# A ScalarE copy placed behind both exponential groups of a half, with three slots of inverse sums, in a four-layer cross-attention kernel

**Trace summary.** One profiled execution on the slowest core, in us unless ns is written; L12 is line 12 of the kernel. 1 busy time (PEld: TensorE's weight loads), 2 busy tenths in 40 slices (PEclk: granted clock), 3 DMA queues, 4 the chain that ended last, 5 costly groups with the idle time before them and its releaser, 6 DMA issues.

```text
span 384.5 us, 10544 instructions
## 1 busy us (share of the span) xinstructions
PE 364.6 (95%) x3554; PEld 317.5 (83%) x3554; DVE 255.3 (66%) x1401; ACT 280.3 (73%) x1176; POOL 206.0 (54%) x236
## 2 busy tenths in 40 slices
PE   8899999999999999999999999999999999997866
PEld 7787798899999998888878878888999998776645
DVE  2999875547447465875766666667464785887672
ACT  4798998757558566756988889897566866666692
POOL 4897944623224236665776765443333436667661
PEclk9699999999999999999999999999999999999698
DMA  8923000000000000000000000000000000000000
GB/s 245 405 85 157 1 5 0 2 3 3 2 0 3 2 2 1 3 2 0 9 9 9 7 3 3 2 3 2 2 1 2 3 2 3 0 3 1 9 9 14
DMA packets 4739, 9.71 MB, mean 25 GB/s; under 512 B 592, under 2 KB 3152, under 8 KB 4432
## 3 DMA queue, kind: packets, MB, share of 16 engines
q1 hardware_dynamic: 4400, 8.72, 6.4%
q10 hardware_dynamic: 288, 0.33, 0.3%
HBM read 8.53 MB, written 0.52 MB: 24 GB/s over the span
## 4 chain that ended last, share of the span: by engine, by line
PE 80%; DVE 14%; ACT 3%; issue 1%; POOL 1%; DVEq 0%; POOLq 0%
PE pt_ps L811 13%; PE scores_ps L798 9%; DVE probs L592 9%; PE v_ps L861 9%; PE q_ps L765 7%; PE fill_ps L673 7%; PE fill_ps L674 7%; PE fill_ps L675 7%; PE v_ps L843 7%; PE scores_ps L785 6%; PE v_ps L832 4%; ACT probs L468 2%; PE v_ps L883 1%; DVE oT L610 1%; DVE qn_lo L575 1%
## 5 line engine op out<-in xcount | busy, mean ns | idle before, releaser
L468 ACT ACTIVATE probs<-probs,negmax 128x128 f32<-128x128 f32 x512 | 198.7, 392 | 82.7 <-DVE negmax L592 82.6
L361 POOL TENSOR_TENSOR probs<-probs,inv 128x512 f32<-128x512 f32 x128 | 136.6, 1070 | 163.0 <-DVE inv L599 162.6
L468 ACT ACTIVATION_READ_ACCUMULATOR probs<-probs,negmax 128x1 f32 x512 | 97.2, 190 | 0.0
L592 DVE CUSTOM_DVE_ANT_0 probs<-scores_ps,col_bias 128x128 f32<-128x128 f32 x256 | 58.2, 284 | 41.0 <-PE scores_ps L798 41.0
L592 DVE CUSTOM_DVE_ANT_0 probs<-scores_ps,no_bias,inv_rms 128x128 f32<-128x128 f32 x256 | 73.5, 343 | 13.2 <-PE scores_ps L785 12.7
L811 PE MATMUL pt_ps<-smalls,probs 128*128 128x128 f32 x512 | 71.9, 285 | 0.0
L811 PEld LDWEIGHTS pt_ps<-smalls,probs 128*128 128x128 f32 x512 | 56.8, 144 | 14.2 <-issue 12.7
L603 DVE COPY probsT<-pt_ps 128x512 f32<-128x512 f32 x96 | 62.9, 683 | 3.5 <-PE pt_ps L811 1.4
L592 DVE DVE_READ_ACCUMULATOR2_ANT negmax<- 128x1 f32 x512 | 42.3, 83 | 0.0
L673 PE MATMUL fill_ps<-c_hi,w_hi 128*128 128x256 f32 x128 | 38.4, 300 | 0.2 <-DVE w_lo L556 0.2
L798 PE MATMUL scores_ps<-kT,qT 64*128 64x128 f32 x512 | 37.2, 285 | 0.0
(11 more groups left out here) (94 smaller groups left out, 596.4 us busy)
## 6 DMA issues: line engine op xcount, KB each, us to landing
kT<-in_kv_w SPq DMA_DIRECT2D x6, 512.0 KB, 5.1
w_qo<-in_qo_w SPq DMA_DIRECT2D x2, 1024.0 KB, 8.5
v<-in_ctxT SPq DMA_DIRECT2D x4, 256.0 KB, 9.2
v<-in_kv_w SPq DMA_DIRECT2D x2, 512.0 KB, 11.1
outT<-x SPq DMA_DIRECT2D x8, 64.0 KB, 1.6
x<-in_xT SPq DMA_DIRECT2D x1, 384.0 KB, 8.2
oT<-in_narrow_kv ACTq DMA_DIRECT2D x1, 320.0 KB, 3.1
wn<-in_narrow_w SPq DMA_DIRECT2D x2, 128.0 KB, 5.2
```

Source lines behind the costliest of these rows:

```text
L361: nc.gpsimd.tensor_tensor(p4, p4, inv[:, o % 2, side, :].unsqueeze(2).broadcast_to([P, 4, S]), ALU.mult,).then_inc(probs_made[side], 1)
L468: last = nc.scalar.activation(e, e, ACT.Exp, scale=-1.0, bias=negmax[:, o % 2, side, q:q + 1], accum_out=rowsum[:, o % 2, side, q:q + 1])
L592: last = nc.vector.tensor_tensor_reduce(out=probs[:, o % PROBS_RING, side, cols], in0=scores_ps[side][:, cols], in1=bias, scale=scale, sca ...
```

**Old kernel.**

- median of 2 runs: 388.58 us (387.53 to 389.64)
- profiled execution, its own time: 386.25 us
- its span: 384.5 us
- TensorE matmul busy (PE): 364.6 us, 95%
- TensorE weight load (PEld): 317.5 us, 83%
- ScalarE (ACT): 280.3 us, 73%
- VectorE (DVE): 255.3 us, 66%
- GpSimd (POOL): 206.0 us, 54%
- mean granted TensorE clock: 0.978
- the chain that ended last: PE 80%, DVE 14%, ACT 3%

**Reference program.**

```python
def narrow_layer(x, cond, wq, wk, wv, wo, norm_w):     # layers 0 and 3
    xn = rmsnorm(x, norm_w)
    q = (xn @ wq).reshape(B, T, 16, 8); k, v = cond @ wk, cond @ wv   # 4 heads of 8, each used by 4 query heads
    attn = softmax(q k^T / sqrt(8))
    return x + (attn v) @ wo

def wide_layer(x, cond, mask_A, mask_B, Wq, Wk, Wv, Wo, bo, tok_A, tok_B):   # layers 1 and 2
    q, k, v = x @ Wq, cond @ Wk, cond @ Wv             # 16 heads of 64
    logits = q k^T / 8 + col_bias                      # -20 * (1 - mask) on the named key columns
    return softmax(logits) v @ Wo + bo + x

x = narrow_layer(x); x = wide_layer(x); x = wide_layer(x); x = narrow_layer(x)
```

**Change tried.** In a half of ScalarE's program the copy of side 1 of the transposes of a narrow octet (`o - 2`) comes behind the exponentials of both sides of `o`, where it came between them. The ring of inverse sums has three slots where it had two.

```diff
-        inv = sb("inv", [P, 2, 2, 4])
+        inv = sb("inv", [P, 3, 2, 4])
@@ normalise (GpSimd)
-                    p4, p4, inv[:, o % 2, side, :].unsqueeze(2).broadcast_to([P, 4, S]), ALU.mult,
+                    p4, p4, inv[:, o % 3, side, :].unsqueeze(2).broadcast_to([P, 4, S]), ALU.mult,
@@ half (ScalarE)
                 if valid(o):
                     exponentials(o, 0)
+                if valid(o):
+                    exponentials(o, 1)
                 if scalar_copy(o - 2):
                     act.wait_ge(pt_full[1], o - 1)
                     nc.scalar.activation(probsT[:, o % 2, 1, :], pt_ps[1][:], ACT.Copy).then_inc(pt_read[1], 1)
-                if valid(o):
-                    exponentials(o, 1)
                 for name in FILLS.get(o, [])[:1]:
                     fill_out(name)
@@ inverse_sums (VectorE)
-                nc.vector.reciprocal(inv[:, o % 2, side, :], rowsum[:, o % 2, side, :]).then_inc(inv_made[side], 1)
+                nc.vector.reciprocal(inv[:, o % 3, side, :], rowsum[:, o % 2, side, :]).then_inc(inv_made[side], 1)
```

**Outcome.** The kernel now needs 5.0% more time.

The changed kernel takes 406.98 us (median of 11 runs, 405.77 to 407.99) where the kernel before took 387.06 us (10 runs): a ratio of 1.050, 95% interval 1.047 to 1.053, so 19.9 us more. The profiled execution took 407.48 us, its span is 405.7 us.

The account below looks back on a forecast made before the run. TensorE was taken to bound the narrow stages. Late copies (4.5 us at most in the middle, 0.5 to 1 us in the first), less 1 to 2 us gained and some absorption, gave about 2 us more: 390.6 us, range 386.5 to 393.8.

Parts of the forecast that it names:

- That the copy comes late to a bounding TensorE: Middle narrow stage: the copy ends about 1.55 us later, so TensorE's weighted values wait 0.9 us in the half shown.
- How many halves pay: Odd halves with one fill: five in the middle stage, 4.5 us at most; first stage perhaps 0.5 to 1 us more.
- That a wait costs only its own length: Narrow stages: each TensorE wait for the copy was counted at its duration, 0.9 us in the half shown.
- That the last stage hides the delay: Last stage: VectorE's chain bounds there, so the late copy was to cost nothing.
- That 1 to 2 us come back from the earlier exponentials: Narrow halves: second side's exponentials about 0.5 us earlier, shortening waits of VectorE (3.4 us) and TensorE (1.3 us); gain 1 to 2 us.
- That the third slot is free: Ring of inverse sums: the third slot adds no work and removes no wait that shows; no size given.
- gains and absorption: Narrow stages: 1 to 2 us gained from earlier exponentials, and small TensorE waits absorbing some of the loss, unsized.
- The opposite case: Narrow stages: VectorE's and GpSimd's small waits, 4.7 us, disappear and the late copy is absorbed; near 384.5 us, no separate chance.

**Why the prediction was wrong: the wait was right, its price was not.**

**The cause, first.** The change makes ScalarE's copy, which TensorE's next weighted values need, 1.55 us later. A half is one of the pipeline's 64 steps, and the middle stage is the narrow stretch of halves 24 to 39, from about 165 us on. In a narrow even half whose odd half before it lasts only 4.15 us, TensorE had less than 0.5 us to spare, so it now stands for about 1.1 us; and behind four of the six such gaps of the middle stage its granted clock falls to half (1.2 GHz) for 3.4 us, which costs 1.6 us more each time. With the copy late in the odd halves of ScalarE's program alone the kernel took 407.3 us, all of the loss; with it late in the even halves alone 383.9 us, no loss at all (the kernel before ran at 386.0 us beside both). With the gaps filled by matmuls whose result nobody reads it took 399.4 us.

**That the copy comes late to a bounding TensorE: right.** The prediction worked out that TensorE would wait 0.9 us for the copy in one half of the middle stage. The trace after shows waits of 1.10 us there. The 0.2 us agree with the time from the copy's end to the first matmul (211.04 to 211.29), which the sum left out.

**How many halves pay: roughly right.** It forecast that the short odd halves with one projection would do it, five in the middle stage, 4.5 us at most. There are six: half 29 carries two projections, but one is a small one, and it lasts 4.15 us like the others. Six waits at 1.1 us are 6.5 us, as the kernel with the gaps filled shows (43.58 against 37.04 us for the six). The mistake here is 2.0 us. The first narrow stage lost 1.4 us by waiting in half 6, beside a forecast of 0.5 to 1 us, and the first wide halves, which still await copies of narrow ones, lost 1.2 us that the sum did not have.

**That a wait costs only its own length: wrong, and this is the step that failed by the most.** The sum priced every wait on TensorE at its duration, and left out what TensorE does after it. Of the six equal gaps in the middle stage four were followed by a stretch at half clock, and those halves lost 2.7 to 2.8 us, the other two 1.2. In the middle stage that is 6.8 us for the clock beside 6.5 us of waiting; in half 6 the kernel lost 3.1 us, and 1.4 us with the gap filled. Over the whole span TensorE's idle time rose by 12.1 us, but the time of its same 3554 instructions rose by 9.1 us. The trace of before had warned of it: its clock fell to 0.79 between 355 and 370 us, in a last stage in which TensorE waits.

**That the last stage hides the delay: wrong.** It was reasoned that VectorE's chain bounds there and would absorb a late copy. The stage took 49.1 us before and 52.4 us after. TensorE's waits in it for the copy rose from 3.5 us in 2 instances to 7.2 us in 4, the longest from 2.6 to 4.1 us, and its idle time from 12.65 to 15.69 us, while its busy time (36.45 and 36.71 us) and its clock (0.90 in both) stayed. So some 3 us of waiting came on top. The clock has a part of its own in this stage: the kernel with the larger ring alone, which does the same work in the same order as the one before, had 0.96 there and took 46.2 us. With the gaps filled TensorE was idle for 13.6 us, but at a clock of 0.85, and the stage took 52.1 us.

**That 1 to 2 us come back from the earlier exponentials: wrong.** VectorE's wait for them did fall, from 3.4 to 1.8 us, but none of these waits lay in the middle stage, and the odd halves from 27 to 37 last 4.1 to 4.2 us in every trace. The longest one, 1.8 us before and 1.4 after, stands in the last half, where TensorE's wait for the copy grew by 1.5 us. With the copy late in the even halves alone, whose exponentials then come earlier, the kernel took 383.9 us, ratio 0.998 (0.993 to 1.003): no gain either, though there VectorE's wait stayed at 3.4 us.

**That the third slot is free: right.** With the larger ring alone, the copy in its old place, the ratio to the kernel before is 1.000 (0.996 to 1.005).

**The sum with the terms as measured.** Between the two profiled executions lie 21.2 us (19.9 between the medians): 6.5 us of waiting in the middle stage, 1.4 us in half 6, 1.2 us in the first wide halves, 3.3 us in the last stage, 8.5 us that went with the clock (6.8 in the middle stage, 1.7 in half 6) and 0.3 us at the start. So the clock is the largest term left out, but not the only failure: the others alone come to 12.7 us, some 400 us for the kernel, which lies above the range up to 393.8 us too. The prediction had put the last stage at nothing, and had taken about 3 us off for gains and absorption that did not come. The opposite case, in which 4.7 us of small waits disappear, was put at 384.5 us, where 388.6 less 4.7 is 383.9; nothing of that kind happened.

**What stays open.** Why some gaps brought the clock down and others did not isn't settled. Of the six gaps of 1.1 us in the middle stage, the one in half 30 has no gap of 0.67 us ahead of it and kept the clock; the other five have one, and half 36 kept the clock even so. With the copy late in the odd halves alone the same four halves fell and the same two did not, while half 6 kept its clock behind a longer wait than in the changed kernel (1.73 against 1.48 us). Nor is it settled why the last stage has a clock of 0.90 in one execution and 0.96 in another of the same work. That the gaps cause the falls in the middle stage is shown, since filling them, or making them 0.3 to 0.5 us, removed all of them.

**What to carry to other kernels.**

Ask of an instruction moved in a helper engine's order not how long it is but how much slack its consumer has, and take that slack in the shortest period of the pipeline, not the mean: here half of the copies could be 1.55 us late for nothing, and the other half cost 5%. Where TensorE bounds, a new wait of about a microsecond is priced with the granted clock behind it, which here doubled the loss of the middle stage; look at the clock in windows before and after. If such a wait can't be removed, cheap matmuls in it give back the clock's share (8 us of 20 here), but removing it gives back all. And a stage in which another engine bounds does not hide a delay for that reason alone: here the late copy added 3 us of waiting in the last stage.

**What the runs showed of the hardware.**

A gap of only 1.1 us in TensorE's work, with a smaller one of 0.67 us ahead of it, was followed by 3.4 us at half clock (0.50 between 211.9 and 215.2 us, 1.00 on both sides). The length of a gap alone does not tell: a like pair of gaps in half 36 left the clock at 1.00, and so did one of 1.73 us in half 6 of another kernel (1.00 between 42.7 and 50.0 us). Gaps of 0.3 to 0.5 us in the same halves left the clock at 1.00 over the 85 us of that stage, and so did gaps of 1.1 us filled with matmuls whose result nobody reads.

Eight exponentials of 128x128 with sums take 3.11 us on ScalarE (207.37 to 210.48), 0.39 us each from start to start, although each is followed by a read of its accumulator listed at 0.19 us: the two overlap, and their busy times can't be added to get the length of a group.
